# Cross-attention and a mixture of experts: experts between the sixth and seventh shared chunk, two chunks added to the output by DMA, four mask matmuls for eight

## Chip, cores and metric

The kernel runs on one core of a Trainium2 chip. The core has five engines that run side by side and meet at semaphores: TensorE (PE, matrix multiply; PEld is its weight load), VectorE (DVE), ScalarE (ACT), GpSimd (POOL) and SyncE (SP, which issues most DMAs). The metric is the device time of one execution in microseconds; the median of three runs is given.

## What is computed

```python
x = x + xattn(layernorm(x), ctx, ctx, mask)          # 64 blocks of 64 tokens, D = 128, 16 heads of 8
h = layernorm(x, ln_g, ln_b).reshape(4096, 128)
logits = h @ Wr                                       # 7 routed experts
top_vals, top_idx = top_k(logits, 2); gates = softmax(top_vals)
# a token takes its place in an expert's queue by order; places past 366 are dropped
ye = (silu(xe @ W1) * (xe @ W3)) @ W2                 # per routed expert, xe = its gathered rows of h
routed[token] += gate * ye[slot]
shared = (silu(h @ W1s) * (h @ W3s)) @ W2s            # for every token
out = x + routed + shared
```

## The kernel before

The 4096 tokens are 32 tiles of 128 (`NT`), two blocks of 64 each, and eight chunks of four tiles (`NC`). Each engine has its instruction list written out by hand; nothing reorders it, and an engine that waits holds up all that stands behind on it.

**Attention** is a software pipeline: `pipeline` calls each engine's `step(i)`, and in step i PE makes the scores of tile i (line 598 adds the mask as a matmul with a selection matrix, line 604 the scores proper; both go to the four banks `scores`), weighs the values of tile i-2 (627), transposes the probabilities of tile i-1 (612), and does the output projection of i-4 (643), the transpose of i-3 (636) and the projections for i+2 (579 to 583). DVE takes the row maximum (983) and subtracts it (989), ACT takes the exponential, POOL spreads the keys over head slots (479). DVE's `take_stats` measures each finished tile; POOL's `token_scale` makes scales of the statistics for the second layer norm, tiles 0 to 23 during attention, 24 to 31 after it.

**Shared expert.** `normalise_chunk` (ACT for chunks 2, 4, 6, POOL for the others) writes normalised rows, SP stores them to `normed` in DRAM, PE transposes them (`to_hidden`, 670), DVE scales them into `h_t` (`scale_chunk`), PE routes them (`route`). A unit n is a chunk or an expert. Its operand is split in a high part (`split_unit`, ACT) and the rest (`lower_unit`, POOL for chunks, DVE for experts); the weights likewise (`split_weights`, `lower_weights`). A slot (n, f) is one of four blocks of the hidden width: `up` (six matmuls, lines 723 to 725), silu on ACT (897), `gate_slot` on DVE (1210), and in the next unit's slots `down` (742), four tiles for a chunk, three for an expert. `up(n, f)` waits for the gate of slot f-2, since two pairs of banks alternate. A chunk's down result stands in bank 4 or 5, and DVE's `add_shared` adds it to `x_sb` (1220); SP then stores the chunk to the output.

**Routing.** While shared slots run, DVE works out both choices of each token, their places (`sum_tiles`, `place_choices`, `rank_choices`, `locate_slots`), the gates and one-hot tables; PE sums these into a table (`fill_table`, 700) after slots 20 to 24, and DVE reads it (`read_table`) after slot 25: which token each expert slot gathers (`from_row`), where it goes (`to_row`), its gate.

**Experts.** POOL gathers an expert's rows from `normed` with three indirect DMAs (546), PE transposes them (`transpose_slots`, 750), DVE scales (`scale_slots`). An expert's three results go through DVE (`gate_output`, the gate's product into `ye`, two buffers) and POOL's three adding indirect DMAs (562), which must follow the stores of all chunks and, expert by expert, each other. POOL's list is: `lower_unit` of chunks up to 6, gathers of experts 0 and 1, `lower_unit(7)`, the other gathers, all scatters. The experts come after the eight chunks, units 8 to 14. The span ends when the last scatter has landed and the engines have met.

```python
            for e in range(E):
                if e == 2:
                    lower_unit(GATHER_UNIT)
                gather(e)
```

## Time and profile before

| | us |
|---|---|
| median of three runs | 310.93 (310.3 to 311.09) |
| profiled execution | 313.42 |
| its span, first to last instruction | 311.7 |
| attention, to the first `up` | 151.4 |
| shared slots, to the first expert's `up` | 91.8 |
| experts, to PE's last matmul | 53.5 |
| after PE's last matmul | 15.1 |

All times are us from the span's start. In a row, `out<-in` are the program's names, then partitions x elements, and `x8` is the number of instructions merged in it. A bracket gives the idle time just before and what ended it; "issue" means that the profile shows nothing that the engine waited for. The duration of a matmul goes to its modelled end, so starts are compared, not ends.

### The profile page before, as it was taken

The numbers are of one execution on the slowest core, as the hardware profiler recorded it, in microseconds if no ns is written. First come the engines' busy times: TensorE is split into PE (matmuls) and PEld (weight loads), VectorE is DVE, ScalarE is ACT, GpSimd is POOL, SyncE is SP. The second block draws the span as 40 slices with busy tenths as digits, with TensorE's granted clock in tenths as the row PEclk, the third lists the DMA queues.
The fourth block names the chain that finished last, engine by engine and source line by source line (L and its number), as shares of the span: only waits on it lengthen the run. The fifth ranks groups of instructions, "written<-read, shape, count | busy, mean of one in ns | idle before, by whom it ended". The sixth has DMA issues, their size and how long they took to land.

```text
span 311.7 us, 11376 instructions
## 1 busy us (share of the span) xinstructions
PE 272.0 (87%) x4713; PEld 229.0 (73%) x4713; DVE 218.4 (70%) x486; ACT 153.3 (49%) x301; POOL 149.4 (48%) x310
## 2 busy tenths in 40 slices
PE   3599999899989999986899999999839999999900
PEld 2377777677777777765668887899728999999900
DVE  3958999889988888986665779974505677776310
ACT  3167777767757677866642353222203444444200
POOL 5444555444545454695471021110377716666464
PEclk9969999999999999997999999999978999999985
DMA  6911333323333330003121011101113312232322
GB/s 199 297 46 40 105 104 103 84 79 107 106 100 104 106 105 22 2 25 116 40 67 45 3 34 34 36 0 37 50 42 86 85 50 27 25 28 25 27 25 25
DMA packets 26819, 20.61 MB, mean 66 GB/s; under 512 B 2496, under 2 KB 23744, under 8 KB 26768
## 3 DMA queue, kind: packets, MB, share of 16 engines
q1 hardware_dynamic: 23072, 17.12, 18.8%
q0 software_dynamic: 3696, 2.76, 6.8%
q8 instruction: 38, 0.62, 0.8%
q14 instruction: 13, 0.11, 0.1%
HBM read 14.23 MB, written 5.64 MB: 64 GB/s over the span
## 4 chain that ended last, share of the span: by engine, by line
PE 75%; DVE 10%; issue 7%; POOL 3%; ACT 2%; DMA 1%; POOLq 1%; SPq 0%; DVEq 0%; ACTq 0%
PE turned_probs L742 11%; PE turned_probs L612 10%; PE scores L723 8%; PE scores L724 7%; PE scores L725 7%; PE scores L604 6%; PE bank L627 6%; PE scores L598 4%; PE bank L583 4%; PE bank L643 2%; PE bank L579 2%; PE bank L580 2%; POOL out_rows L562 2%; PE bank L742 2%; DVE row_max L983 2%
## 5 line engine op out<-in xcount | busy, mean ns | idle before, releaser
L897 ACT ACTIVATE silu<-scores 128x512 f32<-128x512 f32 (+1 forms) x60 | 32.3, 539 | 85.7 <-PE scores L725 85.6
L1210 DVE TENSOR_TENSOR gated<-silu,scores 128x512 f32<-128x512 f32 (+1 forms) x60 | 36.9, 614 | 43.3 <-ACT silu L897 42.7
L479 POOL TENSOR_TENSOR k_masked<-qk,slot_mask 128x512 f32<-128x512 f32 x32 | 33.3, 1040 | 53.6 <-issue 37.6
L723 PE MATMUL scores<-unit_parts,w_high 128*128 128x512 f32 (+1 forms) x120 | 48.9, 408 | 7.1 <-issue 6.2
L983 DVE TENSOR_REDUCE row_max<-scores 128x16 f32<-128x1024 f32 x32 | 39.2, 1224 | 14.6 <-PE scores L604 13.7
L817 ACT ACTIVATE probs_t<-turned_probs 128x1024 f32<-128x1024 f32 x32 | 32.8, 1023 | 33.8 <-PE turned_probs L612 33.8
L742 PEld LDWEIGHTS turned_probs<-w_sb,gated 128*128 128x128 f32 x352 | 46.5, 194 | 3.7 <-DVE gated L1210 1.4
L742 PE MATMUL turned_probs<-w_sb,gated 128*128 128x128 f32 x352 | 47.3, 278 | 0.9 <-DVE gated L1210 0.9
L562 POOL DMA_INDIRECT out_rows<-ye,to_row x21 | 33.1, 1574 | 24.6 <-DMA out_rows<-ye,to_row 13.3
L724 PE MATMUL scores<-unit_parts,w_high 128*128 128x512 f32 (+1 forms) x120 | 44.2, 368 | 0.0
L725 PE MATMUL scores<-unit_parts,w_low 128*128 128x512 f32 (+1 forms) x120 | 44.2, 368 | 0.0
L989 DVE TENSOR_TENSOR shared_room<-scores,row_max 128x1024 f32<-128x1024 f32 x32 | 39.2, 1224 | 1.1
L830 ACT ACTIVATE shared_room<-shared_room,exp_scale 128x1024 f32<-128x1024 f32 x32 | 36.5, 1141 | 5.5 <-DVE shared_room L989 5.3
L612 PE MATMUL turned_probs<-ident,shared_room 128*128 128x128 f32 x256 | 36.5, 287 | 1.1 <-issue 1.1
L627 PEld LDWEIGHTS bank<-v_block,probs_t 128*32 128x32 f32 x2048 | 21.3, 111 | 15.1 <-issue 14.4
L612 PEld LDWEIGHTS turned_probs<-ident,shared_room 128*128 128x128 f32 x256 | 28.5, 145 | 2.9 <-issue 1.2
L723 PEld LDWEIGHTS scores<-unit_parts,w_high 128*128 128x128 f32 x120 | 23.2, 193 | 9.8 <-issue 7.6
L546 POOL DMA_INDIRECT shared_room<-normed,from_row x21 | 20.7, 987 | 17.9 <-DVE from_row L1197 11.9
L627 PE MATMUL bank<-v_block,probs_t 128*32 128x18 f32 x2048 | 24.6, 187 | 2.7 <-DVE att L1008 2.5
L725 PEld LDWEIGHTS scores<-unit_parts,w_low 128*128 128x128 f32 x120 | 22.9, 191 | 2.9
L473 POOL TENSOR_TENSOR unit_parts<-h_t,unit_parts 128x512 fp32r<-128x512 f32 x7 | 9.0, 1284 | 32.0 <-ACT unit_parts L884 32.0
L724 PEld LDWEIGHTS scores<-unit_parts,w_high 128*128 128x128 f32 x120 | 23.2, 193 | 1.5
(186 smaller groups left out, 458.1 us busy)
## 6 DMA issues: line engine op xcount, KB each, us to landing
w_sb<-in_w SPq DMA_DIRECT2D x21, 256.0 KB, 2.9
xc_t<-in_turned SPq DMA_DIRECT2D x32, 128.0 KB, 2.2
out_rows<-x_sb SPq DMA_DIRECT2D x8, 256.0 KB, 2.3
normed<-t_low SPq DMA_DIRECT2D x4, 256.0 KB, 3.5
normed<-shared_room SPq DMA_DIRECT2D x4, 256.0 KB, 2.3
x_sb<-in_x SPq DMA_DIRECT2D x2, 256.0 KB, 3.9
x_sb<-in_x SPq DMA_DIRECT2D x1, 512.0 KB, 5.6
shared_room<-normed,from_row POOLq DMA_INDIRECT x21, 2.5
```

The costliest lines, as they stand in the source:

```text
L479: pool.tensor_tensor(k_masked[:, par, :, :], qk[:, par, 1, :].unsqueeze(1).to_broadcast([P, J, P]), slot_mask[:, :].unsqueeze(2).to_broadc ...
L562: pool.indirect_dma_start(out, bass.IndirectOffsetOnAxis(ap=to_row[:, s:s + 1].bitcast(U32), axis=0), ye[:, e % 2, k, :], None, compute_op ...
L612: ins = pe.transpose(turned_probs[:, c // 4, c % 4 * P:(c % 4 + 1) * P], probs[:, c * P:(c + 1) * P], ident[:, :])
L627: ins = pe.matmul(bank[6][rows, pair * W:(pair + 1) * W], probs_t[:, pair, rows], v_block[:, slot, quarter // 2, pair, :, :].rearrange("p ...
L723: pe.matmul(into, w_high[:, m % 2, k, columns], high, start=True, stop=False)
L724: pe.matmul(into, w_high[:, m % 2, k, columns], low, start=False, stop=False)
L725: ins = pe.matmul(into, w_low[:, m % 2, k, columns], high, start=False, stop=True)
L742: ins = pe.matmul(down_bank(n, k), gated[:, n % 2, f, k * P:(k + 1) * P], w2_sb[:, e, f, :], start=(f == 0), stop=(f == FB - 1))
L830: act.activation(probs[:, :], shifted[:, :, :].rearrange("p h k -> p (h k)"), ACT.Exp, scale=exp_scale[:, bass.ds(n, 1)]).then_inc(exp_rea ...
L983: dve.tensor_reduce(row_max[:, :].rearrange("p (g j) -> p g j", j=J), logits_of_rows, X, ALU.max)\
L989: dve.tensor_tensor(shifted[:, :, :].rearrange("p (g j) k -> p g j k", j=J), logits_of_rows, row_max[:, :].rearrange("p (g j) -> p g j", j ...
L1210: dve.tensor_tensor(gated[:, n % 2, f, 0:width], silu[:, f % 2, 0:width], bank[2 * (f % 2) + 1][:, 0:width], ALU.mult).then_inc(gated_read ...
```

## The change

Unit order: chunks 0 to 5 are units 0 to 5, the seven experts units 6 to 12, chunks 6 and 7 units 13 and 14. The shared weights are split and lowered a second time for the last two.

Output: SP stores chunks 6 and 7 after attention, as `x` without the shared sum, and chunks 0 to 5 when that is added. For those ACT copies the bank to the freed `t_low` (`empty_bank`) and POOL adds it to `x_sb` (`add_shared`); chunk 6's bank is copied over `x_sb`, chunk 7's in four pieces by DVE, each piece from a bank of its own, and POOL adds both to the output by direct accumulating DMAs after all scatters: 512 rows for chunk 6, twice 256 for chunk 7.

POOL: gathers of experts 0 to 2 first, then a gather between scatters.

Attention: the mask line makes four matmuls of 64 rows by 128 columns instead of eight of 64 by 64; `project(1)` and five of DVE's first statistics follow the first scores; POOL's later constants move to step 8. Chunks 0 and 1 are transposed ahead of step 32 and the first two slots run in steps 33 and 34. The table is filled after slots 17 to 21 and read after slot 21; `sum_tiles` scans the counts where they stand in the bank, without the copy `totals` and one subtraction.

```diff
-        COUNT_SLOT = 10
-        TABLE_SLOTS = {20: (0, 1), 21: (2, 3), 22: (4,), 23: (5, 6), 24: (7,)}
-        FIRST_GATHER_SLOT = 30
-        GATHER_UNIT = 7
-        TABLE_READ_SLOT = 25
-
-        CHUNKS_OF_SLOT = (2, 3), (4,), (5,), (6,), (7,)
+        COUNT_SLOT = 8
+        TABLE_SLOTS = {17: (0,), 18: (1, 2), 19: (3, 4), 20: (5, 6), 21: (7,)}
+        AHEAD = 3
+        FIRST_ADDED = 6
+
+        CHUNKS_OF_SLOT = (2, 3), (), (4,), (5, 6, 7)
...
+        EARLY = 6
+        LATE = EARLY + E
+        UNITS = NC + E
...
-            return bank[4 + n % 2][:, k * P:(k + 1) * P] if n < NC else bank[4 + k][:, 0:P]
+            return bank[4 + k][:, 0:P] if is_expert(n) else bank[4 + n % 2][:, k * P:(k + 1) * P]
+
+        def last_bank(k):
+            first = 4 + (UNITS - 1) % 2
+            return bank[(first, 6, 7, 9 - first)[k]][:, 0:P]
...
-            with sp.Fori(0, NC, 1) as c:
+            for c in range(FIRST_ADDED, NC):
+                sp.wait_ge(x1_ready, (c + 1) * CH)
+                sp.dma_start(out_tiles[:, c * CH:(c + 1) * CH, :], x_sb[:, c * CH:(c + 1) * CH, :]).then_inc(x1_stored, 16)
+            for c in range(FIRST_ADDED):
                 sp.wait_ge(summed, c + 1)
-                sp.dma_start(out_tiles[:, bass.ds(c * CH, CH), :], x_sb[:, bass.ds(c * CH, CH), :]).then_inc(out_stored, 16)
+                sp.dma_start(out_tiles[:, c * CH:(c + 1) * CH, :], x_sb[:, c * CH:(c + 1) * CH, :]).then_inc(out_stored, 16)
             sp.wait_ge(scattered, 16 * EB * E)
+            sp.wait_ge(added, 16 * (NC - FIRST_ADDED + 1))
...
-            pipeline(pool, step, {0: later_consts})
+            pipeline(pool, step, {8: later_consts})
             normalise_chunk(3)
             lower_shared()
             normalise_chunk(5)
             for part in range(4):
                 token_scale(SPLIT, NT, part)
+            normalise_chunk(7)
             lower_unit(1)
-            normalise_chunk(7)
+
+
+            def spread_experts():
+                pool.wait_ge(onehot_ready, 1)
+                pool.tensor_tensor(place[:, :, :], one_hot[:, :, :],
+                                   e_index[:, :].unsqueeze(1).to_broadcast([P, CT, E]), ALU.mult)\
+                    .then_inc(experts_spread, 1)
+
+            def add_shared(c):
+                pool.wait_ge(emptied, c + 1)
+                rows = x_sb[:, c * CH:(c + 1) * CH, :]
+                pool.tensor_tensor(rows, rows, t_low[:, c % 2, :, :], ALU.add).then_inc(summed, 1)
+
             lower_unit(2)
-            pool.wait_ge(onehot_ready, 1)
-            pool.tensor_tensor(place[:, :, :], one_hot[:, :, :], e_index[:, :].unsqueeze(1).to_broadcast([P, CT, E]),
-                               ALU.mult).then_inc(experts_spread, 1)
-            for n in range(3, GATHER_UNIT):
-                lower_unit(n)
-
+            spread_experts()
+            add_shared(0)
+            lower_unit(3)
+            add_shared(1)
+            lower_unit(4)
+            add_shared(2)
+            lower_unit(5)
+            add_shared(3)
...
+            for e in range(AHEAD):
+                gather(e)
+                if e < 2:
+                    add_shared(EARLY - 2 + e)
+            pool.wait_ge(table_ready, 1)
+            pool.wait_ge(x1_stored, 16 * (NC - FIRST_ADDED))
+            pool.wait_ge(out_stored, 16 * (FIRST_ADDED + 1))
             for e in range(E):
-                if e == 2:
-                    lower_unit(GATHER_UNIT)
-                gather(e)
-
-            pool.wait_ge(table_ready, 1)
-            pool.wait_ge(out_stored, 16 * (NC + 1))
-            for e in range(E):
+                if e + AHEAD < E:
+                    gather(e + AHEAD)
                 at_least(pool, scattered, 16 * EB * e)
                 for k in range(EB):
                     s = e * EB + k
                     pool.wait_ge(ye_ready, s + 1)
                     pool.indirect_dma_start(out, bass.IndirectOffsetOnAxis(ap=to_row[:, s:s + 1].bitcast(U32), axis=0),
                                             ye[:, e % 2, k, :], None, compute_op=ALU.add).then_inc(scattered, 16)
-
-        POOL_CONSTS = 6
+            pool.wait_ge(scattered, 16 * EB * E)
+            def add_rows(first, last):
+                pool.dma_start(out_tiles[:, first:last, :], x_sb[:, first:last, :], accum_op=ALU.add).then_inc(added, 16)
+
+            for c in range(FIRST_ADDED, NC - 1):
+                pool.wait_ge(emptied, c + 1)
+                add_rows(c * CH, (c + 1) * CH)
+            for half in range(2):
+                pool.wait_ge(last_copied, half + 1)
+                add_rows((NC - 1) * CH + half * CH // 2, (NC - 1) * CH + (half + 1) * CH // 2)
...
-                for b in range(2):
-                    for g in range(G):
-                        rows = slice(g % 2 * S, (g % 2 + 1) * S)
-                        pe.matmul(bank[g][b * S:(b + 1) * S, 0:J * S], row_select[rows, :],
-                                  mask_bias[rows, :].unsqueeze(1).to_broadcast([S, J, S]),
-                                  start=True, stop=False, tile_position=(g % 2 * S, b * S))
+                for g in range(G):
+                    rows = slice(g % 2 * S, (g % 2 + 1) * S)
+                    pe.matmul(bank[g][:, 0:J * S], row_select[rows, :, :].rearrange("p b s -> p (b s)"),
+                              mask_bias[rows, :].unsqueeze(1).to_broadcast([S, J, S]),
+                              start=True, stop=False, tile_position=(g % 2 * S, 0))
...
-                if live(i + 2):
+                if i == 0:
+                    project(1, 1)
+                if live(i + 2) and i != -1:
                     project(i + 2, (k + 2) % RING)
...
+            def first_chunks():
+                to_hidden(0)
+                to_hidden(1)
 
             def first_slot():
                 pe.wait_ge(shared_loaded, 48)
                 shared_slot(0, 0)
 
-
-            pipeline(pe, step, {NT + 1: lambda: to_hidden(0), NT + 2: lambda: to_hidden(1), NT + 3: first_slot})
-            for n in range(NC):
+            def second_slot():
+                pe.wait_ge(h_ready, 2)
+                shared_slot(0, 1)
+
+
+            pipeline(pe, step, {NT: first_chunks, NT + 1: first_slot, NT + 2: second_slot})
+            for n in range(EARLY):
                 for f in range(FB):
                     slot = n * FB + f
-                    if slot:
+                    if slot > 1:
...
+            for k in range(CH - 1):
+                down(EARLY - 1, k)
+            transpose_slots(0)
+            down(EARLY - 1, CH - 1)
             pe.wait_ge(experts_loaded, 48 * E)
             for e in range(E):
                 for f in range(FB):
-                    up(NC + e, f)
-                    if e == 0:
-                        down(NC - 1, f, E, CH)
-                    elif f:
-                        down(NC + e - 1, f - 1, e - 1, EB)
+                    up(EARLY + e, f)
+                    if e and f:
+                        down(EARLY + e - 1, f - 1)
                     if f == 1 and e + 1 < E:
                         transpose_slots(e + 1)
-
-            n = NC + E - 1
+            for n in range(LATE, UNITS):
+                for f in range(FB):
+                    up(n, f)
+                    if n > LATE:
+                        down(n - 1, f)
+                    elif f:
+                        down(n - 1, f - 1)
...
-            pipeline(act, step, {NT - 3: lambda: split_weights(0), NT: lambda: normalise_chunk(2), NT + 1: start_unit})
-            normalise_chunk(4)
+            pipeline(act, step, {NT - 3: lambda: split_weights(0), NT: start_unit, NT + 1: lambda: normalise_chunk(2)})
...
+            def empty_bank(c):
+                n = c if c < EARLY else c + E
+                act.wait_ge(down_done, down_count(n + 1))
+                given = bank[4 + n % 2][:, :].rearrange("p (k d) -> p k d", k=CH)
+                if c < FIRST_ADDED:
+                    if c < 2:
+                        act.wait_ge(t_stored[c], 16 * (NC // TR))
+                    at_least(act, summed, c - 1)
+                    act.activation(t_low[:, c % 2, :, :], given, ACT.Copy).then_inc(emptied, 1)
+                else:
+                    if c == FIRST_ADDED:
+                        act.wait_ge(x1_stored, 16 * (NC - FIRST_ADDED))
+                    act.activation(x_sb[:, c * CH:(c + 1) * CH, :], given, ACT.Copy).then_inc(emptied, 1)
...
+                if n + 1 == EARLY:
+                    empty_bank(EARLY - 2)
+                    split_unit(EARLY)
+                    empty_bank(EARLY - 1)
...
-                if i == FIRST:
-                    dve.wait_ge(x_loaded[1], 16)
-                    input_stats(GROUP, i + 8).then_inc(inputs_measured, i + 8)
-                if live(i + 8):
-                    if i + 8 in (2 * GROUP, NT // 2):
-                        dve.wait_ge(x_loaded[2 if i + 8 < NT // 2 else 3], 16)
+                if i > 0 and live(i + 8):
+                    if i + 8 == NT // 2:
+                        dve.wait_ge(x_loaded[3], 16)
                     input_stats(i + 8, i + 9).then_inc(inputs_measured, 1)
                 if live(i):
                     find_max(i)
                     subtract_max(i)
+                if i == 0:
+                    dve.wait_ge(x_loaded[1], 16)
+                    input_stats(GROUP, 2 * GROUP).then_inc(inputs_measured, 2 * GROUP)
+                    dve.wait_ge(x_loaded[2], 16)
+                    input_stats(2 * GROUP, 2 * GROUP + 1).then_inc(inputs_measured, 1)
...
-                    then(dve.tensor_copy(totals[:, :, :], bank[7][:, 0:CT * E].rearrange("p (c e) -> p c e", e=E)))
+                totals = bank[7][:, 0:CT * E].rearrange("p (c e) -> p c e", e=E)
                 for e in experts:
-                    ins = dve.tensor_tensor_scan(running[:, :, e], totals[:, :, e], zeros[:, :], 0.0, ALU.add, ALU.add)
+                    ins = dve.tensor_tensor_scan(running[:, 1:CT, e], totals[:, 0:CT - 1, e], zeros[:, 1:CT], 0.0,
+                                                 ALU.add, ALU.add)
                 then(ins)
 
             def place_choices():
-                then(dve.tensor_tensor(running[:, :, :], running[:, :, :], totals[:, :, :], ALU.subtract))
...
+            gate_slot(5, 3)
+            lower_weights(1)
+            scale_slots(0)
+            lower_unit(EARLY)
...
+            for k in range(CH):
+                dve.wait_ge(down_done, down_count(UNITS - 1) + k + 1)
+                ins = dve.tensor_copy(x_sb[:, (NC - 1) * CH + k, :], last_bank(k))
+                if k % 2:
+                    ins.then_inc(last_copied, 1)
```

POOL's list from the last chunk's placing to the end, before; 546 is a gather, 562 a scatter, 473 a lowering, 533 a part of the routing:

```order
L533 TENSOR_TENSOR place<-one_hot,e_index 128x448
L473 TENSOR_TENSOR unit_parts<-h_t,unit_parts 128x512 x4
L546 DMA shared_room<-normed,from_row 128x128 x6
L473 TENSOR_TENSOR unit_parts<-h_t,unit_parts 128x512
L546 DMA shared_room<-normed,from_row 128x128 x15
L562 DMA out_rows<-ye,to_row 4224x128 x21
```

And now, from expert 1's gather on (593 a gather, 611 a scatter, 574 an added sum, 615 an adding direct DMA):

```order
L593 DMA shared_room<-normed,from_row 128x128 x3
L574 TENSOR_TENSOR x_sb<-x_sb,t_low 128x512
L593 DMA shared_room<-normed,from_row 128x128 x6
L611 DMA out_rows<-ye,to_row 4224x128 x3
L593 DMA shared_room<-normed,from_row 128x128 x3
L611 DMA out_rows<-ye,to_row 4224x128 x3
L593 DMA shared_room<-normed,from_row 128x128 x3
L611 DMA out_rows<-ye,to_row 4224x128 x3
L593 DMA shared_room<-normed,from_row 128x128 x3
L611 DMA out_rows<-ye,to_row 4224x128 x12
L615 DMA out_rows<-x_sb 128x4x128
L615 DMA out_rows<-x_sb 128x2x128 x2
```

No lowering of a chunk stands among the gathers now; gathers 3 to 6 each stand ahead of a scatter, and three adds come last.

PE at the end of attention, before, from the values of tile 30 to the first `up` (670 transposes a chunk, 723 begins an `up`):

```order
L627 MATMUL bank<-v_block,probs_t 32x18 x32
L612 MATMUL turned_probs<-ident,shared_room 128x128 x8
L643 MATMUL bank<-w_t,att_t 128x128
L636 MATMUL bank<-ident,att 128x128
L670 MATMUL scores<-ident,t_low 128x128 x4
L627 MATMUL bank<-v_block,probs_t 32x18 x32
L643 MATMUL bank<-w_t,att_t 128x128
L636 MATMUL bank<-ident,att 128x128
L670 MATMUL scores<-ident,t_low 128x128 x4
L643 MATMUL bank<-w_t,att_t 128x128
L636 MATMUL bank<-ident,att 128x128
L723 MATMUL scores<-unit_parts,w_high 128x512
```

And now (730 transposes a chunk, 685 weighs values, 670 transposes probabilities, 701 projects, 694 transposes, 783 to 785 are an `up`):

```order
L730 MATMUL scores<-ident,t_low 128x128 x8
L685 MATMUL bank<-v_block,probs_t 32x18 x32
L670 MATMUL turned_probs<-ident,shared_room 128x128 x8
L701 MATMUL bank<-w_t,att_t 128x128
L694 MATMUL bank<-ident,att 128x128
L783 MATMUL scores<-unit_parts,w_high 128x512
L784 MATMUL scores<-unit_parts,w_high 128x512
L785 MATMUL scores<-unit_parts,w_low 128x512
L783 MATMUL scores<-unit_parts,w_high 128x512
L784 MATMUL scores<-unit_parts,w_high 128x512
L785 MATMUL scores<-unit_parts,w_low 128x512
L685 MATMUL bank<-v_block,probs_t 32x18 x32
```

Both transposes moved ahead of tile 30's values, and an `up` stands ahead of tile 31's.

PE around the first expert now (814 is a down, 822 an expert's transposes):

```order
L785 MATMUL scores<-unit_parts,w_low 128x512
L814 MATMUL turned_probs<-w_sb,gated 128x128 x16
L822 MATMUL bank<-ident,shared_room 128x128 x3
L814 MATMUL turned_probs<-w_sb,gated 128x128 x4
L783 MATMUL scores<-unit_parts,w_high 128x366
```

One down of slot (5,3) and three of chunk 5's four stand ahead of the transposes, one behind them; no `up` stands between.

## Rows read from the trace of the kernel before

**Rows 1.** The page's busy time of each engine, share of the span, instructions.

```profile
PE 272.0 (87%) x4713; PEld 229.0 (73%) x4713; DVE 218.4 (70%) x486; ACT 153.3 (49%) x301; POOL 149.4 (48%) x310
```

**Rows 2.** Timeline of PE in an attention step: start us, duration us, instructions [idle before].

```profile
129.37 0.42 PE L598 MATMUL scores<-mask_bias,row_select 64*64 64x256 bf16 x8
129.72 0.69 PE L604 MATMUL scores<-k_masked,qk 32*64 32x256 f32 x16
```

**Rows 3.** One window, line 598 alone: PE busy (matmuls begun), PEld, clock, DMA, GB/s.

```profile
129.37:129.50 0.13, 0.13 (x4) 0.13 (x8) 1.00 0.00 0
```

**Rows 4.** Timeline of VectorE, two attention steps.

```profile
126.69 1.23 DVE L983 TENSOR_REDUCE row_max<-scores 128x16 f32<-128x1024 f32 x1 [0.31 <-PE scores L604]
...
130.51 1.22 DVE L983 TENSOR_REDUCE row_max<-scores 128x16 f32<-128x1024 f32 x1 [0.31 <-PE scores L604]
```

**Rows 5.** Timeline of the start, VectorE and PE.

```profile
11.91 1.06 DVE L958 BATCH_NORM_STATS2 stats_all<-x_sb 128x6 f32<-128x128 f32 x5
...
12.88 1.21 DVE L983 TENSOR_REDUCE row_max<-scores 128x16 f32<-128x1024 f32 x1
...
15.50 0.65 PE L598 MATMUL scores<-mask_bias,row_select 64*64 64x256 bf16 x8 [3.18 <-DVE shared_room L989]
```

**Rows 6.** Timelines of PE and GpSimd, end of attention to slot (1,0).

```profile
143.28 0.73 PE L627 MATMUL bank<-v_block,probs_t 128*32 128x18 f32 x64 [2.34 <-DVE att L1008]
...
162.97 0.47 PE L723 MATMUL scores<-unit_parts,w_high 128*128 128x512 f32 x1 [0.64 <-DVE gated L1210]
...
153.93 0.21 POOL L486 TENSOR_TENSOR variance<-stats_all 128x8 f32<-128x8 f32 x1 [1.54 <-DVE stats_all L1019]
...
159.90 1.29 POOL L473 TENSOR_TENSOR unit_parts<-h_t,unit_parts 128x512 fp32r<-128x512 f32 x1
```

**Rows 7.** Timelines of PE and GpSimd, the slots around the wait before chunk 7.

```profile
220.24 0.48 PE L723 MATMUL scores<-unit_parts,w_high 128*128 128x512 f32 x1
...
222.51 0.48 PE L723 MATMUL scores<-unit_parts,w_high 128*128 128x512 f32 x1
...
223.97 1.05 PE L742 MATMUL turned_probs<-w_sb,gated 128*128 128x128 f32 x8
231.17 0.77 PE L723 MATMUL scores<-unit_parts,w_high 128*128 128x512 f32 x1 [6.16 <-issue]
...
240.83 0.48 PE L723 MATMUL scores<-unit_parts,w_high 128*128 128x512 f32 x1
...
222.28 1.22 POOL L546 DMA_INDIRECT shared_room<-normed,from_row  x1 [11.94 <-DVE from_row L1197]
...
229.80 1.27 POOL L473 TENSOR_TENSOR unit_parts<-h_t,unit_parts 128x512 fp32r<-128x512 f32 x1
```

**Rows 8.** Timelines of PE and VectorE, from expert 0's transposes to its lowered operand.

```profile
240.58 0.49 PE L750 MATMUL bank<-ident,shared_room 128*128 128x128 f32 x3
...
242.37 0.54 DVE L1056 TENSOR_TENSOR unit_parts<-xe_t,unit_parts 128x366 fp32r<-128x366 f32 x1 [0.58 <-ACT unit_parts L884]
```

**Rows 9.** Gathers and scatters: duration ns (min/median/max); us from issue to landing; expert pitch.

```profile
L546 POOL DMA_INDIRECT shared_room<-normed,from_row x21: 943/944/1225, 222.3 to 249.0; - x21
...
L562 POOL DMA_INDIRECT out_rows<-ye,to_row x21: 1546/1553/1920, 257.3 to 306.4; - x21
...
shared_room<-normed,from_row POOLq DMA_INDIRECT x21, 2.5
out_rows<-ye,to_row POOLq DMA_INDIRECT x21, 3.3
...
272.65 0.40 PE L723 MATMUL scores<-unit_parts,w_high 128*128 128x366 f32 x1
...
279.83 0.40 PE L723 MATMUL scores<-unit_parts,w_high 128*128 128x366 f32 x1
```

**Rows 10.** Timeline of the end: PE's last matmuls and GpSimd's last scatter.

```profile
296.23 0.39 PE L799 MATMUL bank<-w_sb,gated 128*128 128x128 f32 x2
...
306.36 1.55 POOL L562 DMA_INDIRECT out_rows<-ye,to_row  x1 [0.30 <-issue]
```

246 lines of the change are left out of this document (134 added, 112 removed).

## The prediction

> **What bounds the kernel now.** I read the page first, then the timeline of each engine stage by stage. TensorE (PE) is busy 87% of the span [rows 1], and nearly all of the rest lies at four places. In the attention loop PE has no gap: a step takes 3.82 us, and VectorE waits 0.31 us of each for PE's scores, not the other way round [rows 2, 4]. Between attention and the steady shared slots PE waits for the last tiles' statistics and what follows from them [rows 6]. Before the last shared chunk it stands still for 6.16 us, because ScalarE's and PE's next operand waits for `lower_unit(7)`, which GpSimd runs only after six gathers; then its matmuls take 0.77 us where they took 0.48, the lower clock [rows 7]. After PE's last matmul 15.1 us are left for the scatters [rows 10]. In a shared slot PE is bound by its own work, 2.27 us from slot to slot [rows 7], and so in an expert, 7.18 us [rows 9]. All sums are made against the profiled execution's span, 311.7 us of a run of 313.42; the median of the three runs is 310.93, so I take the difference off that.
>
> **Start.** VectorE's `bn_stats` x5 stand ahead of the first `row_max` now, from 11.91; PE's first scores are done by then (before the second ones it idles 3.18 us), so `row_max` starts 0.97 late at 12.88 [rows 5]. Moved behind the first `subtract_max`, the five cost nothing: VectorE then idles until the second scores. The second scores, at 15.50 and released by `subtract_max`, come that much earlier [rows 5]. `project(1)` now stands behind the first scores and ahead of `project(2)`; its result goes through ScalarE (0.4) and GpSimd (1.0) and is needed 2 us later, so it fits, with little to spare. GpSimd's first input-scale step starts later with the five and delays `spread_k(2)` into a stretch where PE is still busy. I take -0.8, from 0 to -1.5.
>
> **Mask matmuls.** Eight per step become four, each for all 128 rows of a bank. The four of the first half start at 129.37 and nothing more has started by 129.50; the next line starts at 129.72 [rows 2, 3]. So 0.13 us go to the first half and 0.22 to the second. A matmul of 256 columns streams in about 0.11 to 0.12 (half of a 512-column one: six of an up fill the 1.46 from 222.51 to 223.97 [rows 7]). The second half is thus two rounds; four whole-width matmuls on two row halves are two rounds as well, about 0.24 in place of 0.35. That is 0.11 on PE and, as the line lies between `subtract_max` and the next `row_max`, 0.11 on that circle too. VectorE has 0.31 idle per step to give [rows 4]; in the first 24 steps it has one `bn_stats` more, some 0.2, which still leaves about the 0.11. Price: 31 x 0.11 = -3.4, bounds 0 and -6 (0.2 each, if half of the instructions were half of the time).
>
> The Trainium skill weighs against this: TensorEngine Tiling (Array Packing), Tiling Modes, says that the array splits into four independent 64x64 tiles or two of 64x128, so both forms would need the same number of rounds. By that the term is 0; by the row, where the four tiles start 0.13 us apart, it is -3.4.
>
> **Shared slots in attention's last steps.** Transposing chunks 0 and 1 needs only `subtract_max(31)`, and PE idles 2.34 us there [rows 6]; now both transposes stand in that gap, and the first two ups fill waits between the last `project_out`s. The chain that sets the next stage is: last statistics, GpSimd's `token_scale` (153.93 to 159.90, about 6.0), normalising chunk 7, `lower_unit(1)` [rows 6]. Walking PE, ScalarE and VectorE forward, the last `project_out` comes about 1.2 earlier; ScalarE's `normalise_chunk(2)`, which now stands ahead of `copy_att(29)`, costs some 0.5 that would have come on top. The statistics come 1.2 earlier; slot (1,0), at 162.97 now, only 0.5 earlier because three more transposes and routes stand before it, but slot (1,1) then has none of them behind it. At slot (1,2) I find 2.2 gained. Bounds 0 (the chain through GpSimd gives it all back) and -3.5.
>
> **Table and sums.** Dropping `totals`, one subtraction and the eight `x_sb` sums takes about 0.6 us each off VectorE, but PE does not wait for those. GpSimd's added sums, 1.3 each like its lowering [rows 7], lie in its idle time. `weigh_choices`, `split_gates` and `place_blocks` now stand in one slot, which VectorE overruns, as it overran the slots around them before; PE has two slots of slack on most gates. I take 0, between -0.5 and +1.
>
> **The gap before the experts.** From the slot at 222.51 to the one at 240.83 PE took 18.32 for four slots of 2.27 and 0.33 of transposes: 8.9 us lost [rows 7]. That order is gone; chunk 6's operands are lowered by VectorE among the last expert's slots. What is late next is the first expert. From the last table matmul (t = 0): `from_row` 1.3, first gather issue 1.6, third 4.5 (the first 1.5, the next 1.25), landed at 7.0 [rows 7, 9]. PE needs it after two slots (4.5), 0.65 of waiting for the last gate and three downs of 0.85 (the 2.27 less an up, and a little for the overlap [rows 7]), at 7.7: covered, by 0.7. Then transposes, scale, split, lower take 2.33 (240.58 to 242.91 [rows 8]) against one down: 1.5 idle. So 2.1 lost, a term of -6.8. If the gather lands later than 7.7, that adds one for one.
>
> **First expert and gathers.** An expert costs PE 7.18, of which three downs are some 2.6 [rows 7, 9]. The first has none to fill with, and its chain on ScalarE and VectorE (silu, split of the next weights, silu, gate, `scale_slots`, lowering of the next weights, gate, lowering of the next slots) gives the second expert at +7.0, not +4.6: +2.4, bounds 0.5 and 3. GpSimd's queue now holds gathers between scatters: 3 x 1.25 + 3 x 1.85 = 9.3 us against PE's 7.18 [rows 9]. From the first expert's start (0): expert 0's last scatter goes out at 15.0, when its output is there; then gathers 4, 5 and 6 start at 16.9, 26.2 and 35.5. The last of gather 6 is issued at 38.0 and lands 2.5 later, 40.5; PE wants it at 7.0 + 4 x 7.18 + 3.0 (two ups and a down) = 38.7. PE stalls +1.8 (0 to +4). The gathers before it land in time by 0.3 us and more.
>
> **The end.** Scatters 4, 5 and 6 follow without gathers, each waiting for the one before to land (3.3 from issue [rows 9]), and have landed at 67.9; PE ends at 72.4. So the scatters are hidden, by 4.5 us less what chunk 6's sum needs. What stays behind PE: copies (0.4), two DMA adds of 256 rows, landing, the end. No direct DMA on GpSimd's queue is in the trace. Nearest rows: a gather instruction 0.94, a scatter instruction 1.55 for 128 rows [rows 9]; the high end is by rows, 3.1 for each half and 6.2 for chunk 6. I take 1.55 an instruction, since no indices are read, landing 3.3 after issue, and 2.05 from landing to the end (306.36 + 3.3 to 311.7 [rows 10]): 0.4 + 1.55 + 3.3 + 2.05 = 7.3, where 15.1 stood [rows 10]: -7.8. Low end 0.4 + 0.94 + 2.5 + 2.05 = 5.9 (-9.2); high end 14.1 (-1.0), chunk 6's add then running past PE's end.
>
> By the Trainium skill (DMA: Bandwidth & Descriptors, Anatomy of one DMA, a fit of 2.0 us plus bytes over 436 kB per us) a half's add would land after an estimated 2.3 us; with that for the landing the tail would be 6.3. No run here shows it yet.
>
> **Sum.** -0.8 - 3.4 - 2.2 - 6.8 + 2.4 + 1.8 - 7.8 = -16.8: 310.93 - 16.8 = 294.1 (the profiled execution's span would be 294.9).
>
> **Rivals.** (1) The mask line does not get shorter because its rounds, not its instructions, set it; for it, equal work on the array; against it, the 0.13 between the halves. 297.5. (2) GpSimd's queue sets the end: descriptors made row by row, the two adds behind a late chunk 6. For it, a scatter costs more than a gather for the same rows; against it, nothing in the trace. 294.1 + 6.8 = 300.9. (3) Slower: gathers and scatters in flight together make each other dearer on GpSimd. From scatter 0 on, 27 of them stand in one row in its queue, with 4.5 us of cover; from 0.8 us more for each (27 x 0.8 - 4.5 = 17.1) the gain is gone, and at 0.85 the time is 294.1 + 18.5 = 312.6. Against it, the longest of 42 took 0.37 us over its median [rows 9]. (4) The slots put into attention's end only move the wait, as GpSimd's scale chain still rules: 296.3.
>
> **Chances.** Forecast, 290 to 296: 0.55. Rival 1: 0.14; rival 2: 0.14; rival 4: 0.08; rival 3: 0.04. Better than 290 (mask line at its low end, a cheaper tail, no gather stall): 0.05. The range holds all but rival 3 and the far ends: 287 to 302. A measurement here tells 0.3%, some 0.9 us, from no change. Faster by more 0.95, within it 0.01, slower 0.04.
>
> **What would show it.** The mask line's start to the next line's at 0.24, steps of 3.71; second scores near 14.7; no gap of over 2 us on PE before the first expert, and no low clock there; first expert about 7 us; one wait for gather 6 near 1.8; scatters all landed before PE's last matmul; two adds behind it, 7 us from PE's end to the span's. Wrong would be: steps still of 3.82, GpSimd issuing scatters after PE's end, or an add instruction of 3 us.

## The result, and the profile after

The changed kernel takes 302.77 us (301.82 to 304.06), the kernel before beside it 310.92: a ratio of 0.9744, 95% interval 0.9706 to 0.9783. The forecast was 294.1, with 287 to 302 as its range: the way was right, the size was not, and the time lies 0.8 us outside the range. Ratios and their intervals are worked out from the single runs, those marked slow left out, so they need not be the quotient of two medians. The profiled execution took 301.82, its span is 300.1, where the prediction's span was 294.9.

The page's busy times, which answer to [rows 1]:

```profile
PE 268.1 (89%) x4585; PEld 224.0 (75%) x4585; DVE 220.9 (74%) x484; ACT 158.0 (53%) x310; POOL 160.2 (53%) x318
```

PE is closer to being busy throughout, but not where it was to be. Its timeline, from an attention step to its last matmul (start, duration, instructions, and in brackets the idle time and what ended it); this answers to [rows 2, 7, 10]:

```profile
125.97 0.39 PE L656 MATMUL scores<-mask_bias,row_select 64*128 64x256 bf16 x4
126.30 0.69 PE L662 MATMUL scores<-k_masked,qk 32*64 32x256 f32 x16
...
163.10 0.48 PE L783 MATMUL scores<-unit_parts,w_high 128*128 128x512 f32 x1
...
186.09 0.50 PE L783 MATMUL scores<-unit_parts,w_high 128*128 128x512 f32 x1 [1.56 <-DVE gated L1325]
...
189.72 0.47 PE L783 MATMUL scores<-unit_parts,w_high 128*128 128x512 f32 x1 [1.06 <-DVE gated L1325]
...
210.86 0.48 PE L783 MATMUL scores<-unit_parts,w_high 128*128 128x512 f32 x1
...
219.33 0.41 PE L783 MATMUL scores<-unit_parts,w_high 128*128 128x366 f32 x1 [1.27 <-DVE unit_parts L1173]
...
251.59 0.55 PE L822 MATMUL bank<-ident,shared_room 128*128 128x128 f32 x3 [0.89 <-DMA shared_room<-normed,from_row]
...
261.16 0.55 PE L822 MATMUL bank<-ident,shared_room 128*128 128x128 f32 x3 [2.34 <-DMA shared_room<-normed,from_row]
...
292.69 0.39 PE L891 MATMUL turned_probs<-w_sb,gated 128*128 128x128 f32 x2
```

Read from the top: the mask line takes 0.32 us to the next line, not 0.24. Slot (1,2) starts at 163.10, slot (5,3) at 210.86. Between them PE waits for gates (186.09 and 189.72) where the forecast had nothing. The wait of 6.16 us before the last chunk is gone; the first expert's `up` starts at 219.33 after 1.27 of waiting, at the full clock. Then two waits for gathers, 0.89 and 2.34, and an end of PE at 293.1, 7.0 us before the span's.

A second execution of each kernel shows what of this repeats (the first pair is 313.42 and 301.82 with profile; the second 311.20 and 302.15). Stages in us, by starts of PE's lines; "lost" is the time beyond the work at the steady pace, as the prediction reckons it:

| stage | predicted change | before, two traces | after, two traces | change |
|---|---|---|---|---|
| to the fourth mask line | -0.8 | 24.70, 23.26 | 23.01, 22.93 | -1.7, -0.3 |
| fourth to last mask line | -3.4 | 113.18, 112.95 | 110.91, 109.85 | -2.3, -3.1 |
| last mask line to slot (1,2) | -2.2 | 31.70, 31.66 | 29.18, 29.47 | -2.5, -2.2 |
| lost from slot (1,2) to the last slot before the gap | 0 | 5.0, 5.0 | 9.0, 8.8 | **+4.0, +3.8** |
| lost in the gap before the experts | -6.8 | 8.9, 8.7 | 2.4, 2.4 | -6.5, -6.3 |
| first expert's start to PE's end | 72.4 in all | - | 73.7, 75.2 | **+1.3, +2.8** on the 72.4 |
| PE's end to the span's | -7.8 | 15.1, 14.8 | 7.0, 7.0 | -8.1, -7.8 |

The fourth row is worked out as: before 21 slots in 52.9 us (169.58 to 222.51), after 17 in 47.76 (163.10 to 210.86), less 2.28 each. The gap after is the 8.47 to 219.33 less a slot, four downs and the transposes, 6.05. By the first expert's start 4.2 us of the forecast are missing in the first pair and 5.1 in the second, 4.0 and 3.8 of it in the first bold row; 1.3 and 2.8 more are missing behind it. The medians stand 8.2 apart, the first pair of spans 11.6, the second 9.1: the first trace of before was 2.5 above its median, 1.4 of that in the start, and the first one of after 0.95 below its own.

Where the fourth row's time went stands in the chain that ended last (start, duration, what it ran through), from the end of unit 2 on:

```profile
177.49 1.28 ACT L1030
179.25 1.07 issue
181.71 1.13 DVE keep L1253
182.84 1.25 DVE past L1254
189.48 1.69 DVE carried L1273 x2
193.97 1.09 DVE carried L1273
```

The chain goes through ScalarE's table load and then through two VectorE instructions of 64 columns, over 1.1 us each. VectorE's timeline there:

```profile
181.02 0.69 DVE L1325 TENSOR_TENSOR gated<-silu,scores 128x512 f32<-128x512 f32 x1 [1.58 <-ACT silu L988]
181.62 1.22 DVE L1253 TENSOR_SCALAR keep<-rank 128x64 f32<-128x64 f32 x1
182.76 1.31 DVE L1254 TENSOR_SCALAR past<-rank 128x64 f32<-128x64 f32 x1
184.10 0.23 DVE L1256 SCALAR_TENSOR_TENSOR past<-rank,past 128x64 f32<-128x64 f32 x1
```

And GpSimd's, of the same stretch and of the end:

```profile
181.49 1.29 POOL L574 TENSOR_TENSOR x_sb<-x_sb,t_low 128x512 f32<-128x512 f32 x1 [6.66 <-ACT t_low L1006]
182.74 1.28 POOL L505 TENSOR_TENSOR unit_parts<-h_t,unit_parts 128x512 fp32r<-128x512 f32 x1
...
236.54 1.02 POOL L593 DMA_INDIRECT shared_room<-normed,from_row  x1 [0.30 <-issue]
...
246.44 1.01 POOL L593 DMA_INDIRECT shared_room<-normed,from_row  x1 [0.30 <-issue]
...
255.95 1.01 POOL L593 DMA_INDIRECT shared_room<-normed,from_row  x1 [0.30 <-issue]
...
285.50 1.57 POOL L611 DMA_INDIRECT out_rows<-ye,to_row  x1 [0.30 <-issue]
290.75 1.40 POOL L615 DMA_DIRECT2D out_rows<-x_sb  x1 [3.69 <-ACT x_sb L1010]
293.26 2.42 POOL L615 DMA_DIRECT2D out_rows<-x_sb  x2 [1.11 <-DVE x_sb L1435]
```

Lay the two side by side: `keep` starts 0.13 after the added sum at 181.49 and ends 0.05 after it; `past` starts with the lowering at 182.74 and ends 0.05 after it. In the kernel before the same two take 0.19 and 0.18. The added sum, priced at nothing because GpSimd is idle there, is paid by VectorE, and so is the lowering that now stands right behind it. The last rows show the tail as forecast: the last scatter goes out at 285.50, before PE's end, an add for chunk 6 and two behind PE.

### The profile page after: what moved, and what is told of

It reads as the page before. It is cut to its first block, busy times and chain, and to the rows that moved or that the text cites. A ratio compares the mean times of both kernels' runs of the same rounds, so it can differ in the third digit from the quotient of the medians.

```text
span 300.1 us, 11104 instructions
## 1 busy us (share of the span) xinstructions
PE 268.1 (89%) x4585; PEld 224.0 (75%) x4585; DVE 220.9 (74%) x484; ACT 158.0 (53%) x310; POOL 160.2 (53%) x318
## 3 DMA queue, kind: packets, MB, share of 16 engines
HBM read 14.23 MB, written 6.16 MB: 68 GB/s over the span
## 4 chain that ended last, share of the span: by engine, by line
PE 62%; DVE 14%; POOL 8%; issue 7%; ACT 3%; DMA 3%; POOLq 0%; DVEq 0%; ACTq 0%
PE turned_probs L670 9%; PE scores L662 7%; PE bank L685 7%; PE turned_probs L814 6%; PE scores L783 5%; PE scores L785 4%; PE scores L784 4%; PE bank L642 4%; PE scores L656 4%; POOL out_rows L611 3%; PE bank L638 3%; POOL shared_room L593 3%; PE bank L639 3%; PE bank L701 2%; DVE gated L1325 2%
## 5 line engine op out<-in xcount | busy, mean ns | idle before, releaser
L783 PE MATMUL scores<-unit_parts,w_high 128*128 128x512 f32 (+1 forms) x120 | 48.0, 400 | 6.9 <-DVE unit_parts L1173 3.6
L814 PEld LDWEIGHTS turned_probs<-w_sb,gated 128*128 128x128 f32 x336 | 43.1, 191 | 3.7 <-DVE gated L1325 1.6
L814 PE MATMUL turned_probs<-w_sb,gated 128*128 128x128 f32 x336 | 44.1, 275 | 1.0 <-DVE gated L1325 1.0
L784 PE MATMUL scores<-unit_parts,w_high 128*128 128x512 f32 (+1 forms) x120 | 43.5, 363 | 0.0
L670 PE MATMUL turned_probs<-ident,shared_room 128*128 128x128 f32 x256 | 35.4, 282 | 0.0
L783 PEld LDWEIGHTS scores<-unit_parts,w_high 128*128 128x128 f32 x120 | 22.7, 189 | 10.4 <-issue 5.5
L662 PE MATMUL scores<-k_masked,qk 32*64 32x256 f32 x512 | 23.6, 416 | 1.0 <-issue 1.0
L784 PEld LDWEIGHTS scores<-unit_parts,w_high 128*128 128x128 f32 x120 | 22.7, 189 | 1.4
```

Source lines behind the costliest of these rows:

```text
L662: ins = pe.matmul(bank[g][of, 0:J * S], qk[rows, par, 0, of], k_masked[rows, par, :, of], start=False, stop=True, tile_position=(g * 32, b ...
L670: ins = pe.transpose(turned_probs[:, c // 4, c % 4 * P:(c % 4 + 1) * P], probs[:, c * P:(c + 1) * P], ident[:, :])
L783: pe.matmul(into, w_high[:, m % 2, k, columns], high, start=True, stop=False)
L784: pe.matmul(into, w_high[:, m % 2, k, columns], low, start=False, stop=False)
L814: ins = pe.matmul(down_bank(n, k), gated[:, n % 2, f, k * P:(k + 1) * P], w2_sb[:, e, f, :], start=(f == 0), stop=(f == FB - 1))
```

## The experiments

### Two controls

> The changed kernel once more, as the measure for the runs beside it: 302.8 us, 301.8 to 304; from slot (1,2) to slot (5,3) 47.8 us, waits for gathers 5 and 6 of 0.9 and 2.3 us.

Measured 301.51 us (300.74 to 302.15), before beside it 309.74. The stretch took 47.58, the waits for gathers as in the first trace, with a further 1.3 us in slot (11,2), where the granted clock was 0.77 between 261 and 266 us; in the first trace it was 1.00 there. In the three other runs below that leave the stretch as it is it took 47.56 to 47.59, so differences of a few tenths count.

> The kernel before, a second execution under the profiler, to tell what of its stages differs from one execution to the next: slots, gathers and the tail within 0.1 us of the first trace, irregular waits in attention and the stretches of lower clock elsewhere. If the 313.42 of the first trace was dearer than its median for such stretches, this one stands near 308 to 311.

Measured 311.20, span 309.5. All stages from the last mask line on are within 0.3 us of the first trace; the start is 1.4 shorter, at a granted clock of 0.77 from 17 to 22 us where the first trace had 0.55.

### GpSimd's sums cut to one column

```diff
-                rows = x_sb[:, c * CH:(c + 1) * CH, :]
-                pool.tensor_tensor(rows, rows, t_low[:, c % 2, :, :], ALU.add).then_inc(summed, 1)
+                rows = x_sb[:, c * CH, 0:1]
+                pool.tensor_tensor(rows, rows, t_low[:, c % 2, 0, 0:1], ALU.add).then_inc(summed, 1)
```

> GpSimd's six added sums of chunks 0 to 5 cover one column in place of 512 (the shared sum of these chunks is left out of the output but for that column); everything waits as before. Theory A, an instruction of VectorE that meets one of GpSimd's on SBUF stands until that one is done: locate_slots' `keep` (1.22 us in the changed kernel, 0.19 before) is back at 0.2, `past` (1.31) at 0.2 too, unless the lowering of unit 3 now comes earlier and meets something else; slots (1,2) to (5,3) take 45.5 to 46.8 us in place of 47.8, and the time falls by 1 to 2.3 us. Theory B, VectorE simply has more placing work per slot than fits: `keep` and `past` stay over 1 us or the stretch stays at 47.8 within 0.3, no gain.

Slot (1,2) to (5,3) took 46.16 where the control took 47.58. VectorE's timeline:

```profile
180.07 0.19 DVE L1253 TENSOR_SCALAR keep<-rank 128x64 f32<-128x64 f32 x1
180.17 0.19 DVE L1254 TENSOR_SCALAR past<-rank 128x64 f32<-128x64 f32 x1
...
181.11 1.30 DVE L1262 TENSOR_TENSOR lo<-lo,keep 128x64 f32<-128x64 f32 x1
```

Both instructions are short, and the long one is now `lo`, started 0.06 after the lowering that GpSimd begins at 181.05 and takes 1.28 for. The stretch speaks for theory A; the median time, 301.83, shows no gain. In the profiled execution (301.32, the control's 302.15) slot (5,3) comes 2.1 us earlier than in the control, of which 1.5 is lost again between slots (7,0) and (7,2), where the granted clock was 0.68 from 223 to 228. Whether the other three runs lost time likewise is not shown.

### GpSimd's work in pieces of 128 columns

```diff
-                pool.tensor_tensor(rows, rows, t_low[:, c % 2, :, :], ALU.add).then_inc(summed, 1)
+                for k in range(CH):
+                    rows = x_sb[:, c * CH + k, :]
+                    ins = pool.tensor_tensor(rows, rows, t_low[:, c % 2, k, :], ALU.add)
+                ins.then_inc(summed, 1)
```

(and the lowering likewise)

> The changed kernel with each of GpSimd's lowerings and added sums of 512 columns cut into four of 128. Theory A (VectorE stands until GpSimd's instruction that it meets is done): an instruction of VectorE that meets one now waits for the rest of one piece, at most about 0.45 us; `keep` and `past` together fall from 2.5 to under 1.3 us, and slots (1,2) to (5,3) take 46 to 47 us in place of 47.6. Theory B (too much placing work per slot): 47.6 within 0.3, or more, as GpSimd is done later.

46.29 us in place of 47.58. The time is 300.46, but its runs (298.18 to 301.31) overlap the control's, so the gain shows in the stretch alone. VectorE, then GpSimd:

```profile
179.71 0.38 DVE L1258 TENSOR_SCALAR keep<-rank 128x64 f32<-128x64 f32 x1
180.01 0.18 DVE L1259 TENSOR_SCALAR past<-rank 128x64 f32<-128x64 f32 x1
180.22 0.37 DVE L1261 SCALAR_TENSOR_TENSOR past<-rank,past 128x64 f32<-128x64 f32 x1
180.63 0.45 DVE L1263 SCALAR_TENSOR_TENSOR blk_b<-expert,past 128x128 bf16<-128x128 f32 x1
```

```profile
179.58 1.82 POOL L578 TENSOR_TENSOR x_sb<-x_sb,t_low 128x128 f32<-128x128 f32 x4 [6.24 <-ACT t_low L1011]
181.36 1.69 POOL L507 TENSOR_TENSOR unit_parts<-h_t,unit_parts 128x128 fp32r<-128x128 f32 x4
```

An instruction now loses about 0.2 us, not 1.1; GpSimd's sum takes 1.82 in place of 1.29 (the next one 3.52), which shows in no wait of PE. The work of both is the same as in the changed kernel, so this is the clearest case for theory A. PE's wait for the gate of slot (3,1) fell from the control's 1.38 to 0.47, here and with the sums cut; the wait for that of (3,2) stayed at 1.08 in both.

### GpSimd's sums and lowerings both cut

Edit: the sums as above, and the lowerings of chunks 2 to 5 over one column.

> The changed kernel with both GpSimd's added sums and its lowerings of chunks 2 to 5 cut to one column (the shared sum and the low part of these chunks are left out but for it), so that VectorE meets nothing long on GpSimd from slot (1,2) on but the spread of the experts. Theory A in full (meetings with GpSimd are the whole loss of the stretch): `keep`, `past`, `lo`, the first `eq` and the lanes all at their short durations, slots (1,2) to (5,3) take 44 us or less in place of 47.6. Theory B beside it (too much placing work and two table loads in the same slots): the long durations are gone too, but only 1.5 to 2.2 us are gained, 45.4 to 46.1, the rest being what the early exponential takes out.

44.87 us, between the two forecasts: 2.7 of the 3.8 lost are gone, `keep`, `past`, `lo` and the first `eq` all short; PE still waits 0.76 for the gate of slot (3,2). The time is 298.68, before beside it 308.59. So the meetings are most of the loss and not all of it.

### The exponential and two routines of VectorE earlier

```diff
+                    if f == 0 and n == 2:
+                        act.wait_ge(gate_exp_in, 1)
+                        act.activation(gate_e[:, :], gate_d[:, :], ACT.Exp).then_inc(gate_exp, 1)
...
+            weigh_choices()
             gate_slot(2, 3)
             rank_choices()
+            split_gates()
...
-            weigh_choices()
-            split_gates()
             place_blocks()
```

> The changed kernel with the gates' exponential moved on ScalarE from behind slot (2,3) to behind slot (2,0), and VectorE's weigh_choices and split_gates out of slot (3,1) to (2,2) and (2,3). Theory B (too much placing work and two table loads of 1.28 us in the same slots): PE's wait for the gates of slots (3,1) and (3,2) shrinks, slots (1,2) to (5,3) 45 to 46 us in place of 47.6. Theory A alone (only the meetings with GpSimd cost): 47.6 within 0.5, since these are still met.

45.70 in place of 47.58, time 299.52, while the long instructions are still there (`keep` 1.09, a cast of split_gates 1.20). So theory B holds beside A. The edit moves ScalarE's exponential and two of VectorE's routines together; what each of them gives is not shown. Both theories bear on the same gates: ScalarE's two table loads (1.28 each) make the gate of slot (3,0) late, the meetings make that of (3,1) later, and weigh_choices, split_gates and place_blocks behind it make that of (3,2) late. Taking away either lets the two slots of slack absorb more of the other. PE's waits in this run, in place of 1.56 and 1.06 (1.38 and 1.08 in the control) and one slot earlier:

```profile
181.98 0.50 PE L783 MATMUL scores<-unit_parts,w_high 128*128 128x512 f32 x1 [0.71 <-DVE gated L1324]
...
185.05 0.50 PE L783 MATMUL scores<-unit_parts,w_high 128*128 128x512 f32 x1 [0.52 <-DVE gated L1324]
```

### Four gathers ahead, then three buffers

```diff
-        AHEAD = 3
+        AHEAD = 4
```

> Four gathers ahead of the first scatter in place of three. Theory A, PE's two waits in experts 10 and 11 are for gathers 5 and 6 that stand behind a scatter group too many: gather 6 is issued some 6 us earlier, both waits are gone, time -2 to -3.3 us. Theory B, the wait only moves: scatters go out 1.7 us later, VectorE waits for a free ye buffer instead, and the time is within 0.7 us.

299.72, 1.8 below the control, between the two forecasts. Both waits for gathers are gone, and one new wait stands ahead of the last expert, on VectorE (first fence) for scatters to free a `ye` buffer, which GpSimd's next scatter awaits as well (second fence):

```profile
260.08 0.35 DVE L1409 TENSOR_SCALAR ye<-turned_probs,slot_gate 128x128 f32<-128x128 f32 x1 [1.94 <-DMA out_rows<-ye,to_row]
```

```profile
260.25 1.55 POOL L611 DMA_INDIRECT out_rows<-ye,to_row  x1 [2.00 <-DMA out_rows<-ye,to_row]
```

With a third buffer (`ye` of 3, indexed by `e % 3`, the wait for one expert less):

> Four gathers ahead and three buffers for the experts' results in place of two. If the wait that remained with four gathers ahead is that of VectorE for a free ye buffer (1.94 us), all experts from the second on take 7.2 us, and the time is 2 us below that run and 3.5 to 4 below the changed kernel. Rival: GpSimd's own row of scatters (7.6 us an expert against PE's 7.18) is the bound, and what PE gains comes back as a wait for the last scatters behind PE's end: no gain over that run.

Every expert from the second to the sixth takes 7.18 us and PE's last matmul starts 4.7 us before the control's, yet the time is 300.01, no better than with two buffers: the rival. GpSimd's timeline shows the time coming back behind PE:

```profile
285.90 1.55 POOL L611 DMA_INDIRECT out_rows<-ye,to_row  x1 [0.30 <-ACT x_sb L1010]
289.48 3.84 POOL L615 DMA_DIRECT2D out_rows<-x_sb  x3 [2.03 <-DMA out_rows<-ye,to_row]
```

Chunk 6's add now waits for the last scatter to land, all three adds go out in a row, and the tail is 10.0 us (last matmul's start to the end) where it was 7.3. GpSimd's row from the first gather to the last scatter, with its waits for landings, is now the bound: the end that rival 2 had, though only once PE is faster. The descriptors that rival 2 gives as the reason show in no trace here.

### The mask line alone

In the changed kernel the eight matmuls again:

> The mask line alone undone: eight matmuls of 64 by 64 again. Theory A, the array's rounds set the line and the edit saved next to nothing: line 656 to the next 0.35 in place of 0.32, period 3.82 in place of 3.80, time +0.6 to +1 us. Theory B, the four instructions fewer also shorten the irregular stalls on PE in the attention loop: from the fourth mask line to the last 113.2 us in place of 110.9, time +2.3 us or more. By the prediction's step it would be +3.4.

And the four alone in the kernel before:

> The kernel before with the four mask matmuls alone. If the array's rounds are all there is to it: line 0.32 in place of 0.35, from the fourth mask line to the last 112 us (28 x 0.03 less than 112.95). If fewer instructions also shorten the irregular waits on PE that the profile gives no reason for, 109 to 111 us, as in the changed kernel, and the time 2 us or more below before. By the prediction's step 109.9 us, with a line of 0.24.

With eight, the changed kernel's loop took 112.07 (four: 110.91, 109.85), its time 303.61 against 301.51, the single runs overlapping (301.46 to 304.50, and 300.74 to 302.15). With four, the kernel before took 110.28 (eight: 113.18, 112.95), its time 307.04 against 309.55, a ratio of 0.9939 (0.9900 to 0.9978). Eight in the changed kernel, then four in the kernel before:

```profile
127.83 0.42 PE L657 MATMUL scores<-mask_bias,row_select 64*64 64x256 bf16 x8
128.18 0.69 PE L663 MATMUL scores<-k_masked,qk 32*64 32x256 f32 x16
```

```profile
123.72 0.39 PE L597 MATMUL scores<-mask_bias,row_select 64*128 64x256 bf16 x4
124.05 0.69 PE L603 MATMUL scores<-k_masked,qk 32*64 32x256 f32 x16
```

0.35 against 0.33: the line gains 0.02 to 0.03 a step, 0.6 to 0.8 in 28 steps. The loops differ by 1.2 to 3. Most of the rest is PE idle for no reason that the profile names ("issue"): summed over the loop it is 3.4, 2.9 and 2.7 us with eight, 2.0, 0.9 and, in the kernel before, 1.3 with four. The other traces with four agree: in all eleven the loop took 108.9 to 110.9 and this idle time was 0.4 to 2.0, against 112.1 to 113.2 and 2.7 to 3.4 in the three with eight. Why fewer instructions make it smaller was not tried. The loading of the instructions themselves is a candidate that stays open: the DMA queue that the profile calls "instruction" moved 38 packets with eight matmuls and 37 with four.

### All together

Pieces, the early exponential with its two routines, four gathers ahead and three buffers:

> Pieces on GpSimd, the early exponential, four gathers ahead with three ye buffers, together. If the first two take their waits from the same row of gates, slots (1,2) to (5,3) take 44.3 to 45.7 us; PE ends 7 to 8 us before the changed kernel's end of PE less what the tail gives back; the tail stays at 10 us, as GpSimd's row from the first gather on is moved as a whole; time about 297. Rival: pieces and early exponential gain the same wait, 45.7 and no better than either.

297.43, ratio 0.9630 (0.9567 to 0.9693); the stretch 45.17, so pieces add 0.5 to the early exponential; 1.4 us more are lost there than in the kernel before, for which no run shows the cause; the tail 9.7. And with the sums of chunks 4 and 5 done by VectorE from the bank (the copies and GpSimd's two sums dropped):

```diff
+            add_bank(EARLY - 2)
             scale_slots(0)
             lower_unit(EARLY)
+            add_bank(EARLY - 1)
```

> The same, and the sums of chunks 4 and 5 done by VectorE straight from the bank in the gap before the first expert, in place of ScalarE's copy and GpSimd's sum between the gathers. If GpSimd's row from the first gather to the last scatter sets the end, 2.7 us fewer in it bring the first scatter and the last one 1.5 to 2.5 us forward, the tail falls from 10 to 8 us and the time by 1.5 to 2.5. If the end hangs on ye and the landings instead, within 0.5 us.

295.56 us, ratio 0.9562 (0.9506 to 0.9618): the best of all, 5.9 below the control (before beside the two: 309.55 and 309.74). VectorE's two sums fit its idle time, and the tail, by the same measure, is back at 7.3:

```profile
211.61 0.68 DVE L1406 TENSOR_TENSOR x_sb<-x_sb,turned_probs 128x512 f32<-128x512 f32 x1
...
215.57 0.68 DVE L1406 TENSOR_TENSOR x_sb<-x_sb,turned_probs 128x512 f32<-128x512 f32 x1
```

```profile
281.29 1.55 POOL L614 DMA_INDIRECT out_rows<-ye,to_row  x1 [0.30 <-issue]
285.79 1.39 POOL L618 DMA_DIRECT2D out_rows<-x_sb  x1 [2.95 <-DMA out_rows<-ye,to_row]
```

Chunk 6's add still waits for the last scatter, but goes out 4.1 us after slot (14,3)'s start where it was 3.8 in the changed kernel. PE lost 1.4 us near slot (7,1) in this execution, at a granted clock of 0.66 from 222 to 227, which may flatter the tail.

## Why the prediction was wrong, step by step

- **Table and sums, taken as 0, measured +3.8 to +4.0.** This is the step that failed. It said "GpSimd's added sums, 1.3 each like its lowering [rows 7], lie in its idle time". They lie in GpSimd's idle time and on VectorE's path. `keep` and `past`, begun just behind an instruction of GpSimd, stood until that was done, and cutting, splitting and nearly emptying GpSimd's list gave back 1.3 to 2.7 us of the stretch. GpSimd stands in its turn where it begins later: its sum at 192.53, begun just behind VectorE's `carried` at 192.48, took 2.00 in place of 1.29. Not all of VectorE's instructions stand: the product of `gate_slot`, which reads a bank, took its 0.69 inside that sum (193.28), the reduction `expert` its 0.62 inside another. The Trainium skill, SBUF — State Buffer, section "SBUF: two separate sides", says that VectorE and GpSimd have one port pair in common, which an instruction of GpSimd, or one of VectorE that uses two ports or has two inputs in SBUF, locks for its whole length while the other blocks. The traces agree, with 1.22 for 0.19 at `keep`. The same step said that PE has "two slots of slack on most gates". That slack was spent already: the table loads stand right ahead of these slots, and the three routines put in one slot overrun it. Moving the exponential and two of these routines takes 1.9 out. The cuts overlap, so their gains don't add.
- **Gather stall, +1.8, measured +3.3 and +4.8.** Mechanism right, place right (gather 6), size off. GpSimd's cycle of three gathers and three scatters was 9.9 and 9.5 us (236.54, 246.44, 255.95) where 9.3 was reckoned from the medians; the means of the first trace, 0.99 a gather and 1.57 a scatter, give 9.5. Gather 5 was late too, by 0.89. Of the second trace's 4.8, 1.3 went to a stretch of lower clock behind the wait and not to the gathers.
- **Mask matmuls, -3.4.** The size came out near it (the attention loop lost 2.3 and 3.1; alone in before 2.7 to 2.9), the step did not: the line went from 0.35 to 0.32, not to 0.24, which is rival 1's condition. With eight and with four the second half starts 0.13 after the first, and the next line 0.2 after that (in the changed kernel the first two start at 125.97, all four have started by 126.10, the next line starts at 126.30), so the second half costs the same in both forms and there was no round to be saved. Most of what was gained is idle time on PE that the prediction hadn't looked at; that the size came near is luck. The rule on tiles that the prediction cited (the Trainium skill, TensorEngine Tiling (Array Packing), Tiling Modes) agrees with the line's 0.32 us.
- **Start, -0.8.** Measured -1.7 and -0.3, at unlike clocks: from 17 to 22 us the granted clock was 0.55 and 0.77 in the two traces of before and 1.00 in both of after. In the kernel before with four mask matmuls, where it was 1.00 too, the fourth mask line came at 21.39, earlier than in any trace with the changed start (22.89 to 23.75). There the second scores started at 13.89; in the changed kernel they started at 14.82, near the 14.7 forecast, but PE had waited 1.11 for ScalarE ahead of `project(2)` (13.04) and reached them from there without a gap. So by these traces `project(1)` did not fit behind the first scores for nothing, and no gain of the start's edits is shown at a like clock; they were not tried alone.
- **Shared slots in attention's end, -2.2.** Measured -2.2 and -2.5; every trace of the changed order took 29.2 to 29.5. About 0.7 of it is the clock and not the slots: behind its idle time in this stage the kernel before ran at a granted clock of 0.50 in both traces (144.5 to 146.5 us in the first), and with four mask matmuls, where it stayed at 1.00, it took 30.97.
- **The gap, -6.8, and the first expert, +2.4.** -6.3 to -6.5, and 6.68 us to the second expert where 7.0 was said. No lower clock in the gap, as said.
- **The end, -7.8.** -7.8 and -8.1. One add took 1.40 and two 2.42, a little under the 1.55 taken; a half landed 3.7 us after its issue, where 3.3 was taken. The estimate of 2.3 from the Trainium skill (DMA: Bandwidth & Descriptors, Anatomy of one DMA) doesn't agree with this; the measurement decides.
- **The range.** Its high end was set by rival 2. No rival held a loss among the shared slots; "between -0.5 and +1" for that term was drawn from the work's sum and not from who else uses VectorE's memory port at that moment. Rival 3's mechanism, gathers and scatters dearer together, is small: a gather's mean went from 0.99 to 1.01 and, in the control, 1.05, a scatter's from 1.57 to 1.58 and 1.59, where the rival needs 0.8 more for each. (From scatter 0 on 30 of them stand in the row, not the 27 of its sum.)

## What to carry to other kernels

Work moved to an idle engine isn't free because that engine is idle: look at what the other user of its memory port runs in those microseconds, and cut the moved instruction in pieces if they must meet. Slack of two slots is one sum for everything that falls in them; before a stage is made denser, list all that already eats the slack there, on every engine of the loop. And once PE is relieved at one place, the next bound (here a free buffer, then the row of scatters) may stand within a microsecond: here a wait of 3.3 us, removed, gave 1.8, and the next one, of 2 us, nothing.

## What the runs showed of the hardware

- VectorE's instructions of 64 columns took 1.1 to 1.3 us when they met a GpSimd instruction of 1.28 (0.2 alone), and 0.4 to 0.5 when it was cut in four. A reduction (`expert`, 0.62) and a product that reads a bank (0.69) took no longer beside a sum of GpSimd.
- Half the matmul instructions for the same array work shortened the line by 0.03 us and PE's unexplained idle time in the attention loop from 2.7 to 3.4 us (three traces) to 0.4 to 2.0 (eleven).
- An accumulating direct DMA on GpSimd's queue took 1.21 to 1.68 us to issue and landed 3.3 to 4.5 us after it in the two traces of the changed kernel; three in a row took 1.39 to 2.27 and landed after 4.5 to 5.2 (three buffers).
